# A vision tower on one core: new stage order, stationary q*k logits, stacked selector rows, expert 0's tokens from scaled rows

## What was changed

- Each list of stages has a new order. Chunk 2's patch products become stages F20 to F22, among T0 and chunk 0's QKV; the QKV weights are loaded ahead of chunk 2's pixels. `yT` has two buffers, one for even and one for odd chunks.
- S takes the q*k block as the stationary operand and the 128x8 head mask as the moving one, block by block, so that the logits come out with tokens on partitions; the ScalarE copy and the transposes of L go.
- The high and low rows of positions and biases are stacked on partitions 0 to 39 and 64 to 103, so that one matmul adds both.
- The spread of the attention weights uses four banks where it used two. The scan is done in four parts.
- The low halves of the k, v and output weights move from GpSimd (with a ScalarE scaling) to VectorE; half of the gate additions of chunks 0 and 1 move from GpSimd to VectorE.
- Expert 0's tokens: ScalarE scales the rows of Y by their score, TensorE transposes them, and the halves are cut from PSUM; before, the score was spread by a matmul and VectorE multiplied.
- Down: the special tokens take two matmuls a block (both halves of H in one) in place of three; the clearing of banks ahead of experts 0 and 1 goes.

```diff
-        PE_ORDER = """A0 W1 A1 B0 T0 W2 W0 Q00 A2 Q01 B1 Q02 Q03 T1 S0 L0 Q10 W3 B2 Q11 R0 V0 T2 Q12 P0
-                   Q13 S1 L1 O0 Q20 Q21 R1 V1 Q22 N0 G0 K0 Q23 M0 P1 O1 S2 L2 X0 N1 G1 R2 V2 H00 H01 K1
-                   P2 M1 H02 X1 O2 N2 H03 H10 D0 H11 G2 H12 K2 M2 X2 H13""".split()
-        DVE_ORDER = """A0 B0 F2 C0 U1 U2 W0 W2 A1 W1 T0 B1 C1 Q00 A2 U3 W3 Q01 Q02 Q03 T1 S0 L0 Q10 B2 C2 Q11
-                    R0 V0 Y0 Q12 Q13 P0 T2 S1 L1 O0 Q20 N0 Z0 Q21 R1 V1 Y1 Q22 P1 G0 Q23 S2 O1 N1 Z1 L2
-                    X0 R2 V2 Y2 H00 H01 G1 P2 H02 X1 O2 H03 N2 Z2 H10 H11 D0 G2 H12 X2 H13""".split()
+        PE_ORDER = """F20 T0 F21 Q00 Q01 F22 Q02 S00 S01 T1 Q03 S02 S03 Q10 R0 V0 Q11 Q12 S10 S11 T2 Q13 S12 S13 O0
+                   Q20 R1 V1 Q21 Q22 G0 K0 M0 Q23 X0 H00 S20 S21 S22 S23 O1 H01 R2 H02 V2 H03 G1 K1 M1 D0 X1
+                   H10 H11 O2 H12 H13 G2 K2 M2 X2""".split()
+        ACT_ORDER = """F2 U3 B0 T0 Q00 Q01 B1 Q02 T1 Q03 L0 Q10 R0 I0 B2 Q11 Q12 T2 P0 Q13 L1 I1 Q20 R1 Q21 N0 Q22
+                    G0 E0 X0 Q23 P1 H00 L2 I2 H01 R2 H02 N1 H03 G1 E1 X1 P2 H10 H11 H12 H13 N2 G2 E2 X2""".split()
+        DVE_ORDER = """A0 B0 C0 F2 W0 U1 T0 U2 A1 W1 B1 Q00 C1 Q01 A2 E0 Q02 B2 C2 T1 Q03 L0 U3 Q10 R0 V0 Q11 Y0 Q12
+                    T2 P0 Q13 L1 O0 N0 Q20 Z0 R1 Q21 V1 Q22 G0 Q23 Y1 X0 P1 H00 L2 O1 N1 H01 Z1 H02 R2 V2 H03
+                    G1 Y2 X1 P2 H10 H11 O2 N2 H12 Z2 H13 G2 X2""".split()
...
+        SPREAD_BANKS = [(3, 4, 6, 7), (3, 4, 6, 7), (0, 1, 7, 0)]
...
-                        act.wait_ge(tok_mm, SLOTS)
                         act.wait_ge(px_lo, sum(PX_PIECES))
...
                 elif stage[0] == "X":
-                    act.wait_ge(x0_ready, EK * (c + 1))
+                    act.wait_ge(sc_ready, c + 1)
+                    for s in sl:
+                        A.activation(Y[:, s, :], Y[:, s, :], ACT.Copy, scale=SC[:, s, 0:1]).then_inc(x0_scaled, 1)
                     for k in range(EK):
-                        tokens_hi(0, EK * c + k)
+                        act.wait_ge(x0_mm, EK * c + k + 1)
+                        A.activation(xh[0][c][:, k, :], x0_bank(k)[:, 0:w], ACT.Copy, scale=SXS).then_inc(xs_hi, 1)
...
-                    zero_sums(ZEROED[c])
...
-                        ins = cut_products(dst, [((w2_of(wh, par, m)[:, k * P:(k + 1) * P],
-                                                   w2_of(wl, par, m)[:, k * P:(k + 1) * P]),
-                                                  (Hh[:, jb, m, 0:NSP], Hl[:, jb, m, 0:NSP]))
-                                                 for m in range(HK)], start=False, stop=False, free=True)
+                        for m in range(HK):
+                            mm(dst, w2_of(wh, par, m)[:, k * P:(k + 1) * P], Hhl[:, :, jb, m, 0:NSP], start=False,
+                               stop=False, skip_group_check=True)
+                            ins = mm(dst[:, 0], w2_of(wl, par, m)[:, k * P:(k + 1) * P], Hh[:, jb, m, 0:NSP],
+                                     start=False, stop=False, skip_group_check=True)
...
                 elif stage[0] == "S":
-                    pe.wait_ge(qk_ready, MK * (c + 1))
-                    bank5_free(stage)
-                    for m in range(MK):
-                        ins = mm(bank[5][0:HEADS, 0:w], blk[:, m, :], qk_[par][:, m, 0:w], start=m == 0,
-                                 stop=m == MK - 1)
-                    ins.then_inc(logits_T_mm, 1)
-                elif stage[0] == "L":
...
+                    m = int(stage[2])
+                    if m == 0:
+                        bank5_free(stage)
+                    pe.wait_ge(qk_ready, MK * c + m + 1)
                     for i, s in enumerate(sl):
                         a, _ = slot_cols(s, c)
+                        ins = mm(bank[5][:, i * HEADS:(i + 1) * HEADS], qk_[par][:, m, a:a + P], blk[:, m, :],
+                                 start=m == 0 and i == 0, stop=m == MK - 1, skip_group_check=True)
```

More of the change, by code:

```diff
@@ L440, in _, with load_pixels @@
         def _(sp):
-            for c in range(NCH):
+            def load_pixels(c):
                 for i in range(PX_PIECES[c]):
@@ L516, in _, with x0_bank @@
             sp.wait_ge(out_done, 16 * (1 + TILES // 3))
+        def x0_bank(k):
+            return bank[5 + 2 * k]
         def y2T_bank(c, k):
@@ L559, in _ @@
                 c = int(stage[1])
[L560 to L570, removed]
+                if stage[0] in "WUF":
                     continue
@@ L590, in _ @@
                 for e, stages in ((0, WEIGHTS_AT), (1, NEXT_WEIGHTS_AT)):
-                    if stage in stages:
-                        i = stages.index(stage)
+                    for i in (i for i, at_ in enumerate(stages) if at_ == stage):
                         part = wst[:, e, i * HID:(i + 1) * HID]
@@ L745, in _ @@
                                  ).then_inc(th_ready, 1)
[L746 to L755, removed]
+                elif stage[0] == "I":
+                    act.wait_ge(th_ready, MK * (c + 1))
+                    A.activation(th[:, :, 0:w], th[:, :, 0:w], ACT.Identity, bias=half32[:], scale=SO / 2
+                                 ).then_inc(sig_ready, 1)
                 elif stage[0] == "L":
@@ L782, in _ @@
                                      ).then_inc(y2T_ready, 1)
+                elif stage[0] == "E":
                     act.wait_ge(gate_sub, c + 1)
@@ L921, in special_sums @@
             def special_sums(first, count, done):
-                spec = bank[0][:, 0:EK * NEXP * NSP].rearrange("p (k e t) -> p k e t", k=EK, e=NEXP)
-                V.tensor_scalar(ysp[:, :, first:first + count], spec[:, :, first:first + count], 1.0 / (ST_ * SW),
-                                None, ALU.mult).then_inc(done, 1)
+                spec = bank[0][:, 0:2 * EK * NEXP * NSP].rearrange("p (h k e t) -> p h k e t", h=2, k=EK, e=NEXP)
+                spec = spec[:, :, :, first:first + count]
+                low = ysp_low[:, :, first:first + count]
+                steps.then(V.tensor_scalar(low, spec[:, 1], 1.0 / (ST_ * SW), None, ALU.mult))
+                V.scalar_tensor_tensor(out=ysp[:, :, first:first + count].rearrange("p k e t -> p k (e t)"),
+                                       in0=spec[:, 0].rearrange("p k e t -> p k (e t)"), scalar=1.0 / (ST_ * SW),
+                                       in1=low.rearrange("p k e t -> p k (e t)"), op0=ALU.mult, op1=ALU.add
+                                       ).then_inc(done, 1)
             def special_outputs():
@@ L1125, in _ @@
                     dve.wait_ge(u_ready, MK * (c + 1))
-                    steps.then(V.tensor_tensor_scan(STt, DEC, U, 0.0, ALU.mult, ALU.add))
+                    for m in range(MK):
+                        a = m * B * SEG
+                        steps.did(V.tensor_tensor_scan(STt[:, a:a + B * SEG], DEC[:, a:a + B * SEG],
+                                                       U[:, a:a + B * SEG], 0.0, ALU.mult, ALU.add))
+                    steps.wait()
                 elif stage[0] == "Y":
@@ L1304, in down @@
                                        [((Hh[:, jb, m, a:a + P], Hl[:, jb, m, a:a + P]),
-                                         (w2_of(wh, par, m), w2_of(wl, par, m))) for m in range(HK)], start=False,
-                                       stop=False, free=True)
+                                         (w2_of(wh, par, m), w2_of(wl, par, m))) for m in range(HK)],
+                                       start=static and e < RAW and TPC * c + i in FIRST_IN_BANK, stop=False,
+                                       free=True)
                 if c == 0:
@@ L1358, in spread @@
             def spread(c, ms):
+                banks = SPREAD_BANKS[c]
                 for m in ms:
-                    n = MK * c + m
-                    if n >= 2:
-                        pe.wait_ge(u_ready, n - 1)
-                    mm(bank[3 + m % 2][:, 0:width(c)], k16[0:2 * HEADS, K_SPREAD + m * P:K_SPREAD + (m + 1) * P],
+                    if banks[m] in banks[:m]:
+                        pe.wait_ge(u_ready, MK * c + banks.index(banks[m]) + 1)
+                    mm(bank[banks[m]][:, 0:width(c)], k16[0:2 * HEADS, K_SPREAD + m * P:K_SPREAD + (m + 1) * P],
                        attn_T[:, 0:width(c)], start=True, stop=True).then_inc(aB_mm, 1)
             def bank5_free(stage):
-                for kind, read, each in (("S", logits_T_ready, 1), ("L", logit_sub, 1), ("R", attn_T_ready, 1),
-                                         ("M", gate_sub, 1), ("X", x0_ready, EK)):
+                for kind, read, each in (("S", logit_sub, 1 / MK), ("R", attn_T_ready, 1),
+                                         ("M", gate_sub, 1), ("X", xs_lo, EK)):
                     if before(stage, kind):
-                        pe.wait_ge(read, each * before(stage, kind))
+                        pe.wait_ge(read, int(each * before(stage, kind)))
             pe.wait_ge(filled, 4)
@@ L1379, in add_row, with tok_tile @@
```

(52 more changed lines are left out.)

218 lines of the change are left out of this document (112 added, 106 removed).

## What the kernel has to compute

```python
def tok(x, W, b, cls_token, pos_embedding, gamma, beta):
    h = concat([cls, patches(x) @ W + b]) + pos_embedding
    return layernorm(h) * gamma + beta

def attn(x, ...):                       # x = layernorm(h)
    q, k, v = x @ Wq + bq, x @ Wk + bk, x @ Wv + bv        # 8 heads of 64
    decay = sigmoid(alpha)
    def step(state, qkv):
        attn = softmax(einsum('bhd,bhd->bh', q_t, k_t) * scale, axis=-1)   # over heads
        return decay * state + (1 - decay) * attn[..., None] * v_t
    out = (q * states + sigmoid(q * aug_param)) @ Wo + bo
    return layernorm(out) * ln_scale + ln_bias

def ffn(x, wg, w1, w3, w2):             # x = layernorm(h)
    scores = softmax(x @ wg)
    top_scores, sel = top_k(scores.T, 1024)
    routed = x[sel] * top_scores
    out = scatter_add(silu(routed @ w1) * (routed @ w3) @ w2)

h = concat([cls_tok, tok(x)]); h = h + attn(layernorm(h)); return h + ffn(layernorm(h))
```

## Baseline

| | |
|---|---|
| median of 3 runs | 482.76 us |
| the profiled execution | 483.31 us |
| its span | 481.5 us |
| TensorE busy | 427.0 us (89%), 3070 matmuls |
| VectorE busy | 318.9 us (66%) |
| ScalarE busy | 185.2 us (38%) |
| GpSimd busy | 143.0 us (30%) |
| chain that ended last | TensorE 65%, VectorE 22%, ScalarE 5%, issue 5%, GpSimd 2%, DMA 1% |
| mean granted TensorE clock | 0.937 |

### Profiler output for the unedited kernel

How to read it: one execution, slowest core, us unless ns; L and a number is a source line. 1 busy time by engine, 2 the same in 40 slices (tenths; PEclk the granted TensorE clock), 3 DMA queues, 4 the chain that set the end, 5 groups by cost and what they waited for, 6 DMA issues and landing times.

```text
span 481.5 us, 8162 instructions
## 1 busy us (share of the span) xinstructions
PE 427.0 (89%) x3070; PEld 283.0 (59%) x3070; DVE 318.9 (66%) x639; ACT 185.2 (38%) x365; POOL 143.0 (30%) x139
## 2 busy tenths in 40 slices
PE   6989867967764997889899899999999999999995
PEld 5755433534332664556666576776776776776774
DVE  4896697697586664996698666566566566563353
ACT  5565635232242435332234433433433433433311
POOL 1176238446054040322255214224223223200000
PEclk9998988975856798999999999999999999999999
DMA  8801400000000000500154004004004000000001
GB/s 295 339 2 56 206 1 0 1 1 1 1 0 0 1 1 1 184 1 1 35 200 181 0 1 182 1 1 181 0 0 180 0 0 0 1 1 1 2 34 71
DMA packets 7591, 26.08 MB, mean 54 GB/s; under 512 B 1960, under 2 KB 2400, under 8 KB 6408
## 3 DMA queue, kind: packets, MB, share of 16 engines
q1 hardware_dynamic: 7528, 25.66, 14.4%
q0 software_dynamic: 32, 0.00, 0.0%
HBM read 24.34 MB, written 1.32 MB: 53 GB/s over the span
## 4 chain that ended last, share of the span: by engine, by line
PE 65%; DVE 22%; ACT 5%; issue 5%; POOL 2%; DMA 1%; DVEq 0%; SPq 0%; ACTq 0%
PE bank L1212 21%; PE bank L1213 20%; PE bank L1214 20%; DVE front L1126 2%; DVE odd_chunk L1004 2%; DVE front L1113 2%; DVE front_weights L1028 2%; DVE front L1134 2%; DVE stats L817 2%; PE bank L1513 2%; ACT Y L716 1%; DVE H L1164 1%; DVE front L811 1%; POOL rstd L543 1%; DVE odd_chunk L1134 1%
## 5 line engine op out<-in xcount | busy, mean ns | idle before, releaser
L1004 DVE SCALAR_TENSOR_TENSOR odd_chunk<-bank,odd_chunk 128x384 f32<-128x384 f32 (+1 forms) x96 | 53.3, 555 | 83.1 <-PE bank L1214 77.8
L698 ACT ACTIVATE front_weights<-odd_chunk 128x384 f16<-128x384 f32 (+1 forms) x96 | 50.3, 524 | 114.2 <-DVE odd_chunk L1004 114.2
L1028 DVE TENSOR_TENSOR front_weights<-odd_chunk,front_weights 128x384 f16<-128x384 f32 (+1 forms) x96 | 65.3, 680 | 23.5 <-ACT front_weights L698 22.8
L607 POOL TENSOR_TENSOR odd_chunk<-y2T,front 128x384 f32<-128x384 f32 (+1 forms) x42 | 49.7, 1216 | 100.3 <-DVE odd_chunk L811 37.0
L1212 PE MATMUL bank<-wh,front_weights 128*128 128x256 f16 x288 | 78.5, 273 | 0.3 <-DVE front_weights L1028 0.3
L1214 PE MATMUL bank<-wh,front_weights 128*128 128x256 f16 x288 | 78.5, 273 | 0.0
L1213 PE MATMUL bank<-wl,front_weights 128*128 128x256 f16 x288 | 78.5, 273 | 0.0
L688 ACT ACTIVATE odd_chunk<-bank 128x384 f32<-128x384 f32 (+1 forms) x96 | 46.0, 479 | 82.4 <-PE bank L1214 82.1
L1212 PE MATMUL bank<-odd_chunk,wh 128*128 128x384 f16 (+1 forms) x192 | 64.9, 338 | 6.3 <-DVE odd_chunk L1004 6.1
L1213 PE MATMUL bank<-odd_chunk,wh 128*128 128x384 f16 (+1 forms) x192 | 65.0, 339 | 0.0
L1214 PE MATMUL bank<-odd_chunk,wl 128*128 128x384 f16 (+1 forms) x192 | 64.7, 337 | 0.0
(11 more groups left out here) (212 smaller groups left out, 749.2 us busy)
## 6 DMA issues: line engine op xcount, KB each, us to landing
wst<-w SPq DMA_DIRECT2D x8, 1024.0 KB, 5.0
wst<-w SPq DMA_DIRECT2D x8, 512.0 KB, 5.8
front<-score_rows SPq DMA_DIRECT2D x6, 576.0 KB, 6.3
front<-xT SPq DMA_DIRECT2D x4, 576.0 KB, 8.5
wst<-wqkv SPq DMA_DIRECT2D x1, 1536.0 KB, 14.1
front<-xT SPq DMA_DIRECT2D x3, 384.0 KB, 5.2
out_patch<-front SPq DMA_DIRECT2D x3, 384.0 KB, 2.3
wst<-tok_w SPq DMA_DIRECT2D x3, 256.0 KB, 4.8
```

Source lines behind the costliest of these rows:

```text
L607: ins = G.tensor_tensor(X32[:, k, a:a + w], y2T[:, k, a:a + w], sB[:, par, a:a + w], ALU.mult)
L698: A.activation(Hh[:, (par + c) % 2, m, 0:w], Tt[:, m % 2, 0:w], ACT.Copy).then_inc(h_hi, 1)
L1004: V.scalar_tensor_tensor(out=Tt[:, m % 2, 0:w], in0=hidden_bank(static, e, i, 1)[:, 0:w], scalar=ST_ / (SXS * SW), in1=sg[:, m % 2, 0:w], ...
L1028: V.tensor_tensor(Hl[:, (par + c) % 2, m, 0:w], Tt[:, m % 2, 0:w], Hh[:, (par + c) % 2, m, 0:w], ALU.subtract).then_inc(h_lo, 1)
```

## On the chip

The kernel now needs 3.9% more time.

The kernel became slower: 500.62 us (median of four runs, 500.08 to 501.44) against 483.13 us for the kernel before on the same chip. The ratio is 1.0387, with a 95% interval of 1.035 to 1.0424.

A forecast was written before the change was run, and what follows sets the result against it. TensorE was taken to bound the expert stage, and the chain between VectorE, ScalarE and TensorE the part ahead. Terms 4 + 5 + 3 + 4 + 2 = 18 us off 482.8 gave 465 us, between 452 and 483.

The forecast's parts named there:

- what moves this chain moves the expert stage as a whole: Ahead of the expert stage: shortening the chain between VectorE, ScalarE and TensorE moves that whole stage; no size of its own.
- two windows: Before the expert stage, 96 to 108 and 144 to 156 us: TensorE works only 7.62 and 5.63 us, at reduced clock.
- with chunk 2's product out of the way of the first QKV I take 4 us: Start of the kernel: chunk 2's pixel split moves behind chunk 0's norms, its product off the first QKV's way; 4 us.
- 5 us for the logits: Logits of each chunk: a 0.36 us ScalarE copy, a transpose pass and two hand-overs go; about 2 us each, 5 in all.
- 3 for banks and the second yT buffer: Attention-weight spread: four banks remove most of TensorE's 7.3 us of waits, second yT starts the next chunk early; 3 us.
- 4 for two-column products: Expert stage: 64 of 192 two-column products go, at 164 ns overlapped; at most 10.5 us, 4 taken.
- 2 for clearings: Expert stage: ten of 15 bank clearings of 379 ns, also overlapped, go; 2 us.
- The rival: VectorE's list, nearly full: weight splits land ahead of chain steps, delaying them more than is saved; 487 us, slower 0.15.

## Afterwards

### Why the prediction was wrong

Forecast were 465 us, 18 us fewer; measured were 500.62, 17.5 more than before.

**The main cause.** The front stage ends with the last chunk's chain: its output product O2, residual and norm, the gate, and expert 0's tokens. From the start of O2 to the expert stage this chain passes from engine to engine, and its first part, to the transposes, took 13.7 to 16.9 us in every kernel that was traced. The new order puts O2 behind expert 0's down product and three of its hidden products that stood behind O2 before, and what stands ahead of it in TensorE's list is late as well: O2 started at 181.64 us instead of 162.58, 19.1 us later, and the span ended 17.7 us later. From the start of O2 to the end it took 317 to 319 us in the kernels before and after and in six of the nine others, with parts of the change put back or moved. Of the 19.1 us, 8.0 are there at the first query product, 9.2 at chunk 2's queries, and the other 9.9 arise between these and O2. That a late place of O2 costs the time was shown by moving O2 and its followers back alone, in a kernel with the old order and all new operations but the scaled rows: from 483.49 to 495.08 us, with O2 10.8 us later and TensorE waiting 5.33 us for the chain instead of 0.30. The prediction rightly said that what moves this chain moves the expert stage as a whole. But it looked at how busy TensorE was in two windows and counted what got shorter; for what the new list does to O2 it had no term at all. Both windows (96 to 108 and 144 to 156 us) did fill, TensorE's work in them rising from 7.62 to 10.63 us and from 5.63 to 7.14, and that was no gain: the first is full of chunk 2's queries, which began at 97.64 us instead of 88.45.

**The step that failed first** was "with chunk 2's product out of the way of the first QKV I take 4 us", a gain from putting chunk 2's patch products behind the first transposes. The first query product started 8 us later (42.32 instead of 34.34). The second patch product of chunk 2, put between the first transposes and the QKV, waited 5.79 us for a bank that chunk 1's norm reads. On VectorE's list that norm stood behind three weight splits and the split of chunk 0's tokens, and for the input of the latter VectorE waited 3.67 us, because TensorE's transposes came after chunk 2's first patch product. With the start alone put back the changed kernel took 492.85 us, some 8 us less. This cost isn't a constant, though: with the old later order and without scaled rows the new start cost only 1.4 us (484.85 against 483.49), since in that order TensorE waits for VectorE anyway (busy for 22 to 23 of the 24 us from 96 on) and O2 began at the same 165.3 us. With the scaled rows in the same later order it cost 8.4 us (501.05 against 492.65): slack takes up a delay once.

**The terms for the operations** (5 us for the logits, though three chunks at the stated 2 us each are 6; 3 for banks and the second yT buffer, 4 for two-column products, 2 for clearings) were gains on paper. With the old order and all new operations but the scaled rows, the kernel took 483.49 us, a ratio of 1.0023 with an interval of 0.9988 to 1.0058: of the 14 us nothing showed. The traces say why for some. The logits lost the ScalarE copy of 0.36 us, but a chunk's logits went from eight matmuls in 2.75 us to 24 in 5.12 us where the granted clock was 0.50 (chunk 0's 32 took 1.85 us twice at full clock). The 7.4 us of waits in the spread became one of 4.9 us, because chunk 2 uses one of its three banks twice. Two-column products start about 0.025 us apart, so the 64 that went are worth 64 x 0.025 = 1.6 us by this estimate and not 4: the mean of 164 ns is the time in the pipe. Ten of the 15 clearings of whole banks did go. Yet the expert stage took 291 us before and after. It now began at half clock (granted 0.50 from 208 to 212 us, against 1.00 from 192 to 196 before), so that expert 1's first twelve products took 3.8 us instead of 2.0; whether that ate what the products and clearings gave was not tried.

**A term that was missing** is the scaled rows. They put ScalarE's scaling, transposes and an eviction between the scores and expert 0's tokens. In the old order they cost 9.2 us (492.65 against 483.49): three waits of 6.38, 2.87 and 4.24 us for ScalarE, 13.5 in all, where the old product waits 4.3. For the same reason putting back the later part of the order alone gained nothing (501.05 us), while with the old product put back beside it the kernel took 484.85. In the new order they cost nothing that could be measured (500.62 against 499.72): there the last chunk's chain is late already, and the same wait is only 2.0 us.

**The rival** that was given, weight splits on VectorE that land ahead of chain steps (487 us, with a chance of 0.15 of being slower at all), was right that an engine follows its list and that this can cost more than is saved. It had the wrong item of the list: of the three weight splits only the last, 1.1 us on the chain, stood in the wait at the start, and the place of O2 on TensorE's own list was not thought of.

**What stays open.** The three costs are not additive: the later order costs 14.9 us with the new start and the old product (499.72 against 484.85), 5 with the old start (ratios to the kernel before of 1.0127 and 1.0023), and nothing with the scaled rows (500.62 against 501.05). So the 17.5 us can't be dealt out to the parts of the change one by one. Moving O2 alone cost more (11.6 us) than the whole later order did in the same company (5), so other parts of that order would have to give some of it back (an inference: it was not tried). It wasn't tried which part of the start (bank, load order, TensorE's or VectorE's list) makes its 8 us. Nor was it shown that putting O2 earlier repairs the new order: one such list, with the start put back and scaled rows kept, brought O2 forward by only 2.6 us, added a wait of 7.41 us elsewhere and took 497.8 us, more than the 492.85 without it.

### What to carry to other kernels

Before a list is reordered, find the chain on which the next stage waits and note when its first step starts; an order that fills early gaps with work that the chain's own end will need as filler moves the gap to where nothing is left to fill it. Time saved in operations off that chain showed nothing here, and costs on it can hide behind one another: putting one part back shows its cost only in the company in which it is measured, so two changes that may hide each other are timed in all combinations. A mean time in the pipe is not what a small matmul costs; take the distance of starts.

### What the runs showed of the hardware

A TensorE that was busy all the time was not at full clock at once. In the kernel after it ran at half clock (1.2 GHz, granted 0.50) from 128 to 140 us, though busy for all of the 8 us from 132 on, after having worked only 2.52 of the 4 us ahead; then it rose to full clock (2.4 GHz) (windows: busy us per engine, granted clock, DMA share):

```profile
128.00:132.00 4.00, 2.52 (x8) 1.20 (x9) 3.97 (x4) 0.00 (x0) 3.90 (x2) 0.50 0.02 4
132.00:134.00 2.00, 2.00 (x9) 1.48 (x8) 1.97 (x5) 1.64 (x4) 0.00 (x0) 0.50 0.00 0
134.00:136.00 2.00, 2.00 (x11) 2.00 (x11) 1.18 (x3) 1.48 (x2) 0.00 (x0) 0.50 0.00 0
136.00:138.00 2.00, 2.00 (x11) 2.00 (x11) 0.72 (x2) 1.79 (x2) 0.00 (x0) 0.50 0.00 0
138.00:140.00 2.00, 2.00 (x11) 1.50 (x12) 1.08 (x7) 1.13 (x3) 0.00 (x0) 0.50 0.00 0
140.00:142.00 2.00, 2.00 (x15) 1.54 (x14) 0.18 (x1) 1.86 (x2) 0.00 (x0) 0.70 0.00 0
142.00:144.00 2.00, 2.00 (x21) 1.79 (x19) 0.76 (x2) 0.00 (x0) 0.00 (x0) 1.00 0.00 0
```

This stretch holds the 24 small matmuls of chunk 2's logits. The output products, groups of 13 matmuls of 256 columns, took 2.73 us from group to group in chunk 1, mostly at half clock (138.27 to 141.00), and 1.42 us in chunk 2 at full clock (181.64 to 183.06): 210 and 109 ns a matmul. The Trainium skill, page "TensorE: Matmul & The Clock Gate", section "Wait — 56ns, not 53.3ns?", states that back-to-back matmuls of N columns start N / 1.2 GHz apart at half clock and N / 2.4 GHz plus about 2.5 ns apart at full clock; worked out from that page, 256 columns are estimated at 213 and 109 ns, and the trace agrees.
